# Adding the scaled down-projection blocks to the residual on GpSimd instead of VectorE

**Trace summary.** How to read it: one execution, slowest core, us unless ns; L and a number is a source line. 1 busy time by engine, 2 the same in 40 slices (tenths; PEclk the granted TensorE clock), 3 DMA queues, 4 the chain that set the end, 5 groups by cost and what they waited for, 6 DMA issues and landing times.

```text
span 1599.5 us, 20866 instructions; the slowest of 8 cores (1596.9 to 1599.5 us)
## 1 busy us (share of the span) xinstructions
PE 1519.2 (95%) x7424; PEld 649.6 (41%) x7424; DVE 730.7 (46%) x1261; ACT 398.3 (25%) x460; POOL 101.5 (6%) x182
## 2 busy tenths in 40 slices
PE   4999999999999899899999999999999999999995
PEld 2443333333333344444444444444444444444442
DVE  0354666676666534452235422245222255222387
ACT  0103777777777301511100011000010100101100
POOL 4000000000000000021100011100111000110000
PEclk9999999999999999999999999999999999999998
DMA  9940110101102992067740477720677701777122
GB/s 179 161 71 14 27 27 14 27 14 27 27 1 73 243 159 53 14 107 113 111 66 1 66 112 111 112 35 1 98 111 112 115 1 17 111 112 116 27 106 106
DMA packets 37906, 119.97 MB, mean 75 GB/s; under 512 B 3504, under 2 KB 11824, under 8 KB 35888
## 3 DMA queue, kind: packets, MB, share of 16 engines
q0 software_dynamic: 31776, 98.68, 39.0%
q1 hardware_dynamic: 6032, 19.97, 3.5%
HBM read 208.91 MB, written 8.39 MB: 136 GB/s over the span
## 4 chain that ended last, share of the span: by engine, by line
PE 82%; DVE 7%; issue 5%; ACT 3%; DMA 2%; POOL 0%; DVEq 0%; ACTq 0%; POOLq 0%
PE Bk L537 38%; PE Bk L571 14%; PE Pq L198 7%; PE Bk L451 6%; PE Po L322 5%; PE Ps L305 4%; ACT ExpT L360 3%; PE Bk L182 3%; PE Bk L189 3%; DMA Xf<-x 2%; DVE X L636 1%; DVE Tmp L633 1%; DVE ExpT L378 1%; DVE Stat L486 1%; DVE Sh L258 1%
## 5 line engine op out<-in xcount | busy, mean ns | idle before, releaser
L360 ACT ACTIVATE ExpT<-Ps 128x1024 bf16<-128x1024 f32 (+1 forms) x320 | 296.4, 939 | 100.9 <-PE Ps L305 100.1
L537 PE MATMUL Bk<-Xb,Wu 128*128 128x512 bf16 x1408 | 318.2, 379 | 0.0
L537 PE MATMUL Bk<-Xb,Wg 128*128 128x512 bf16 x1408 | 318.2, 379 | 0.0
L571 PE MATMUL Bk<-Wd,At 128*128 128x512 bf16 x1408 | 304.9, 379 | 1.3 <-DVE Tmp L633 1.3
L604 DVE SCALAR_TENSOR_TENSOR At<-Bk,Su,Gs 128x512 bf16<-128x512 f32 x88 | 66.1, 751 | 443.9 <-PE Bk L537 440.9
L581 ACT ACTIVATE Gs<-Bk,Sg 128x512 bf16<-128x512 f32 x88 | 60.6, 688 | 763.2 <-PE Bk L537 763.2
L571 PEld LDWEIGHTS Bk<-Wd,At 128*128 128x128 bf16 x1408 | 137.6, 98 | 167.9 <-issue 2.2
L537 PEld LDWEIGHTS Bk<-Xb,Wu 128*128 128x128 bf16 x1408 | 137.8, 98 | 165.8
L537 PEld LDWEIGHTS Bk<-Xb,Wg 128*128 128x128 bf16 x1408 | 137.7, 98 | 165.6
L322 PE MATMUL Po<-ExpT,Vst 128*128 128x512 bf16 (+3 forms) x768 | 164.4, 330 | 25.1 <-DVE AoT L395 14.5
L633 DVE TENSOR_TENSOR Tmp<-Bk,SdB 128x512 f32<-128x512 f32 x128 | 88.1, 689 | 89.4 <-PE Bk L571 89.3
(11 more groups left out here) (63 smaller groups left out, 734.4 us busy)
## 6 DMA issues: line engine op xcount, KB each, us to landing
Wg<-wg POOLq DMA_DIRECT2D x44, 512.0 KB, 8.5
Wu<-wu POOLq DMA_DIRECT2D x44, 512.0 KB, 11.2
Wd<-wd POOLq DMA_DIRECT2D x44, 512.0 KB, 5.6
Xf<-x POOLq DMA_DIRECT2D x16, 512.0 KB, 52.7
Wq<-wq POOLq DMA_DIRECT2D x16, 512.0 KB, 5.1
X<-xt SPq DMA_DIRECT2D x4, 2048.0 KB, 30.6
Wo<-wo POOLq DMA_DIRECT2D x4, 2048.0 KB, 25.0
out<-X SPq DMA_DIRECT2D x8, 1024.0 KB, 4.0
```

What stands on the lines that cost most here:

```text
L360: a.activation(ExpT[:, (n % R) * 1024:(n % R + 1) * 1024].rearrange("p (e c) -> p e c", c=512)[:, :, 0:w2], Ps[n % 2][:].rearrange("p (e c ...
L537: mm = t.matmul(out[:], w[:, dc * 128:(dc + 1) * 128], Xb[:, dc * NO + th * 512: dc * NO + (th + 1) * 512], start=(dc == 0), stop=(dc == 15))
L571: mm = t.matmul(Bk[4 + k % 4][:], At[s][:, tt * 128:(tt + 1) * 128], Wd[s][:, fq * 512:(fq + 1) * 512], start=(s == 0), stop=(s == GRP - 1))
```

**Old kernel.**

| what | value |
|---|---|
| median of 3 runs | 1601.4 us (1601.22 to 1624.46) |
| the profiled execution | 1601.18 us, span of its slowest core 1599.5 us |
| PE busy | 1519.2 us (95%) |
| DVE busy | 730.7 us (46%) |
| ACT busy | 398.3 us (25%) |
| POOL busy | 101.5 us (6%) |
| chain that ended last | PE 82%, DVE 7%, issue 5%, ACT 3%, DMA 2% |

**Reference program.**

```python
def _qlinear(x, wq, scale):
    W = (wq.astype(jnp.float32) - 128.0) * scale[:, None]
    return jnp.einsum('bsd,hd->bsh', x, W)
gate = jax.nn.silu(_qlinear(x, wq_gate, s_gate))    # 2048 -> 5632
up = _qlinear(x, wq_up, s_up)
ffn = _qlinear(gate * up, wq_down, s_down)          # 5632 -> 2048
x = _layernorm(x + _L0_attn_ref(x, Wq, Wk, Wv, Wo), axis=-1)
x = _layernorm(x + ffn, axis=-1)
```

**Modification.** The add of `Tmp` to `X32` leaves VectorE's loop and becomes an instruction of GpSimd, in a new function `pool_add`, which runs once per group between GpSimd's weight loads. GpSimd waits for the multiply (`s_tm`) and signals the add (`s_ev`). VectorE's multiply still waits for the add of two blocks before, and in the last group its statistics still wait for the add of their own block. The wait on `s_xf`, the first layer norm in `X32`, moves to GpSimd too.

```diff
@@ dve_ffn
                 if g == 0:
                     v.wait_ge(s_sd, 16)
-                    v.wait_ge(s_xf, 8)
                 last = g == NG - 1
                 for i in range(32):
                     tt, fq, k = i // 4, i % 4, 32 * g + i
-                    xs = X32[:, tt * D + fq * 512: tt * D + (fq + 1) * 512]
                     v.wait_ge(s_dn, k + 1)
                     if k >= 2:
                         v.wait_ge(s_ev, k - 1)
                     v.tensor_tensor(Tmp[k % 2][:], Bk[4 + k % 4][:], SdB[:, fq * 512:(fq + 1) * 512],
                                     ALU.mult).then_inc(s_tm, 1)
-                    v.wait_ge(s_tm, k + 1)
-                    v.tensor_tensor(xs, xs, Tmp[k % 2][:], ALU.add).then_inc(s_ev, 1)
                     if last:
                         v.wait_ge(s_ev, k + 1)
                         dve_stats(v, 1, tt, fq)
@@
+        def pool_add(g, grp):
+            if grp == 0:
+                g.wait_ge(s_xf, 8)
+            for i in range(32):
+                k = 32 * grp + i
+                xs = X32[:, i * 512:(i + 1) * 512]
+                g.wait_ge(s_tm, k + 1)
+                if grp >= 1:
+                    g.wait_ge(s_ev, k - 31)
+                g.tensor_tensor(xs, xs, Tmp[k % 2][:], ALU.add).then_inc(s_ev, 1)
@@ block.gpsimd
             for c in range(NH):
                 if c >= 1:
                     g.wait_ge(s_u, DONE[c - 1])
-                if c >= GRP:
+                if c >= GRP and c % GRP == 0:
+                    pool_add(g, c // GRP - 1)
                     g.wait_ge(s_dn, 32 * (c // GRP))
...
+            pool_add(g, NG - 1)
```

**Predicted.** TensorE was taken to bound the first three down projections, VectorE's chain the last. There 32 adds on GpSimd cost 0.6 us more each: 1601.4 + 19 = 1620.5 us; predicted 1621 us, range 1613 to 1634.

**Effect.** The kernel now needs 1.3% more time.

The kernel with the change takes 1622.7 us (median), against 1601.6 us for the kernel before in the same series of runs: 21.1 us more, a ratio of 1.0128 with a 95% interval of 1.0114 to 1.0143. It is slower, by less than 2%. Some executions of these kernels fall in a slower state of the chip; the ratios and intervals leave these out, the medians do not.

A forecast was written before the change was run, and what follows sets the result against it.

The forecast's parts named there:

- slack: First three down projections: TensorE sets the pace, so freeing VectorE of its adds gains nothing.
- The 1.3 us that TensorE waited for multiplies: First three down projections: TensorE waits only 1.3 us for the multiply, which waits 89.3 us for TensorE.
- a serial chain: Last down projection: multiply, add and statistics follow without a gap on VectorE, 2.18 us from multiply to multiply.
- one more crossing: Last group, each block: one more hand-over between engines, 0.1 us on top of the add.
- The forecast of 19 us: Last group: 0.6 us more per block, 32 x 0.6 = 19 us, all at the kernel's end.
- the estimated add: GpSimd's add in the last group: estimated at 1.2 us, between bounds of 0.69 and 1.38 us.
- the same sum: Last group's 32 blocks: 1601 us at 0.69 us without extra crossing, 1630 at 1.38 us with 0.2 us of crossings.
- the lower end of its range: Whole kernel: 1613 us, the low end of the predicted range of 1613 to 1634 us.
- 32 x 0.66: Last group: the skill's 1.96 times VectorE's add time, 0.66 us more per block, 21 us in all.
- some 10 us more: TensorE, waiting longer for each bank, could be granted a lower clock and add some 10 us.

**Why the prediction was right.**

The main cause: in the last of the four down projections each of VectorE's 32 statistics waits for the add of its own block, and VectorE's next multiply comes behind the statistics. The add on GpSimd therefore stays in the chain that ends the kernel, with 1.27 us in place of 0.69. In the profile of the kernel with the change VectorE is idle for an add 32 times, 51.0 us in all; before it was once, for 0.5 us. Moving only these 32 adds gives the whole cost, 1622.9 us; moving the other 96 alone gives 1601.26 us, the time before (1601.4 us).

**The first three groups gain nothing.** The forecast said that VectorE had slack there and GpSimd's add would fit. TensorE delivers a block every 2.38 us, the add takes 1.27 us, and with 96 adds on GpSimd the kernel's ratio to the one before is 1.000 (0.999 to 1.001). VectorE's idle time grows, and nothing was waiting for it. The 1.3 us that TensorE waited for multiplies before the change, which the forecast read as small for these groups, fell in the last group; in these it waited for none.

**The last group pays per block.** The forecast took the step from multiply to multiply as a serial chain and added 0.6 us to it: an add of 1.2 us instead of 0.69, and 0.1 us for one more crossing. Measured, the step goes from 2.18 to 2.86 us: 0.58 us from the longer add, 0.10 us from the hand-over (multiply to add 0.88 us instead of 0.78). On one core (core 7), the stretch from the first to the last multiply of the group grew from 81.6 to 102.5 us, 20.9 us over 31 steps or 0.67 us each; times 32 that is 21.6 us, and the kernel lost 21.1 us. The forecast of 19 us was short by 2 us, nearly all of it in the estimated add: 1.2 us where 1.27 was measured. The predicted 1621 us stands against 1622.7. The mechanism was read from the kernel and its trace, but the 1.2 us was not: it was chosen between 0.69 and 1.38 us, for which the same sum gives 1601 and 1630 us. That the forecast came within 2 us is in part luck, and the lower end of its range, 1613 us, was not worked out from anything.

**The ratio in the Trainium skill.** The Trainium skill (GPSIMD Engine Reference, Elementwise side-by-side cycle accounting) gives GpSimd 1.96 times VectorE's time for a float32 add of 2048 columns. The traces here show 1265 ns on GpSimd after the change against 692 ns on VectorE before it, at 512 columns: 1.83 times, so the skill's ratio is somewhat high for this size. The forecast made 21 us of it, 32 x 0.66, which is what was measured, but by luck: that sum left out the hand-over, and with the measured 0.10 us it is 24 us.

**The clock did not join in.** The forecast feared some 10 us more if TensorE, waiting longer, were granted a lower clock; the 10 us stood without a source. Over 60 us of the last group (1540 to 1600 us) in which TensorE was busy for 45.7 us the granted clock was 1.00, the 2.4 GHz level. It fell only after TensorE's last matmul.

**The wait is the cause, not the add.** With the statistics moved one block later and the adds still on GpSimd, at the same 1264 ns, the kernel takes 1593.76 us, and VectorE waits 1.2 us for adds instead of 51.0. The same later statistics with the adds on VectorE give 1596.47 us. So on this kernel the second engine is worth 2 to 3 us when its result is asked for a block later, and costs 21 us when it is asked for at once.

**What to carry to other kernels.**

Handing an operation to an idle engine shortens the busy time of the one it leaves, but on this kernel it helped only where that engine set the pace and did not itself wait for the result. Before the move, look for the next instruction on the old engine that reads the result: if it stands right behind, the operation remains in the chain at the slower engine's duration, plus the hand-over. Let independent work, such as the next block's multiply, come between, and the same move turns from a loss of 21 us into a gain of 2 to 3 us here. The new order alone, with the adds left on VectorE, gained some 5 us.

**What the runs showed of the hardware that was not expected.**

With the adds on GpSimd and the statistics one block later, VectorE's final scaling of a tile (float32, 2048 columns, in place in SBUF) takes longer when it starts while an add of GpSimd is running. Two places of that run's timeline:

```profile
1540.67 1.27 POOL L656 TENSOR_TENSOR X<-X,Tmp 128x512 f32<-128x512 f32 x1 [1.11 <-DVE Tmp L640]
...
1541.24 1.79 DVE L591 TENSOR_SCALAR X<-X,Mv,Rstd 128x2048 f32<-128x2048 f32 x1
...
1559.96 1.26 POOL L656 TENSOR_TENSOR X<-X,Tmp 128x512 f32<-128x512 f32 x1 [1.40 <-DVE Tmp L640]
...
1560.23 2.07 DVE L591 TENSOR_SCALAR X<-X,Mv,Rstd 128x2048 f32<-128x2048 f32 x1
```

Alone it takes 1.35 us. Here it takes 1.79 and 2.07 us, and both times it ends 1.08 to 1.09 us after the add does (1541.94 to 1543.03, 1561.22 to 1562.30), though it started 0.70 us before the add's end in the one case and 0.99 us in the other. So some 0.27 us of its 1.35 us lie before the add's end, however long the overlap: it waits for the add to finish rather than running slower beside it. Seven of the eight scalings of the run start within an add and take 1.78 to 2.07 us; the last one meets none and takes 1.35 us. The add keeps its 1.27 us. VectorE's multiplies (one operand in PSUM) and its statistics overlap adds in the same run and take no longer: a multiply that starts at 1544.53 us, within the add from 1543.83 to 1545.10, takes 0.69 us. The Trainium skill (SBUF — State Buffer, Who interferes with whom) says that of a VectorE instruction in a 2-port mode and a GpSimd instruction the one that issues first holds their shared ports for its whole length and the other is fully blocked, while a VectorE instruction with at most one SBUF input outside those modes does not contend. The trace agrees with both as far as it goes: it does not show which mode the scaling ran in, and it has no add that starts within a scaling. In the kernel with the change the scaling never meets an add, because VectorE's order keeps them apart (1345 to 1348 ns for all eight), and so this played no part in its time.
